# Spreading expert weights over partitions: SBUF-to-SBUF transfers in place of bf16 matmuls, in an eight-core decoder

## The chip, the cores and the metric

The kernel runs on all 8 cores of one Trainium2 chip. Each core computes 128 of the 1024 output rows (4 sequences of 256 tokens, two cores to a sequence), with no exchange between cores. The metric is device time in microseconds (us) of the slowest core; smaller is better. The time before is 100.66 us, the median of three runs (100.43 to 101.97).

## The reference

Two decoder layers on `x` (4, 256, 128): each is pre-norm attention, pre-norm cross attention to a context, and a pre-norm mixture of experts. The kernel calls these six stages A to F. The change is in stage C, the first mixture of experts, and in stage E, the second cross attention.

```python
# stage C: 16 experts of width 64, the best two of each token, and a shared expert
scores = softmax(xf @ Wg.T); wk, idx = top_k(scores, 2)
cw = sum(one_hot(idx, 16) * wk[..., None], axis=1)        # token x expert, two entries not zero
h  = u * silu(g)         where u, g = split(einsum('td,edh->teh', xf, W1))
z  = einsum('te,teh,ehd->td', cw, h, W2)
out = z + gated_mlp(xf @ Ws1) @ Ws2
...
# stage E: softmax(q k^T / 4) v with 8 channels a head and 16 heads; then the output projection
```

## The kernel before, in words

The program of every engine is written out by hand. `PLAN` is one list of steps in a fixed order; every engine walks it and emits those steps that it has a function for, so PLAN sets the order within each engine, and semaphores (`sem(...)`, with the count that `due(...)` works out) set the order between engines. `busy` steps (L475) are matmuls of zeros that keep TensorE occupied; `C.busy.5.2` is two of them into PSUM bank 5.

**Stage C.** The 256 tokens stand in the columns. There is one block for the shared expert (block 0) and eight blocks of two experts (128 hidden channels on the partitions). For each block, TensorE computes gate and up (`gu`, L689, into one of four PSUM banks), ScalarE the tanh (`th`, L887), and VectorE two products (`ga`, L1142, and `h`, L1147), which give `hT`. Expert blocks are then multiplied by the routing weight of their expert (`cwh`, L1159), and TensorE adds each block's down projection into bank 7 (`z`, L726). A fifth `gu` onwards waits for the `h` four blocks before it.

The routing weights come out as `cw`, tokens on partitions (L1133 on VectorE). What `cwh` needs is, for block b, a tile of 128 partitions x 256 tokens whose first 64 partitions hold the weight of expert 2b and whose last 64 that of expert 2b+1. Before, this goes so: GpSimd splits `cw` into three bf16 parts that add up to it (L420 to L429, five instructions); TensorE transposes them (`cwt`, L702) and ScalarE copies them to SBUF (`cwT`, L891); then, for every two blocks, TensorE multiplies with a 0/1 selector (`cb`, L714, two matmuls of 48 x 128 x 256) into PSUM, from where `cwh` reads. The selector and a bf16 identity are made once on ScalarE (L836, L948).

**Stage E.** Exponentials come in four pairs of heads' scores: ScalarE writes `p` (L868, one of 128 x 1024 for each pair), VectorE clips it (`pc`, L1071), and TensorE adds up the sums (`den`, ones times the exponentials) and the values (`pv`), both through L589. PLAN has `den` and `pv` of a pair together, pair by pair. `cross_sums` waits, in stage E, for the clips of all four pairs before the sums of the first.

SyncE (SP) issues every transfer: eleven loads at the start, then it waits for `out` and issues the store.

Of the kernel before, what the change touches and what calls it, by code (L numbers as in the profile page):

```python
# [38 lines left out]
CONSTS = [("iota", 16), ("share", NW), ("half", SHARERS), ("experts", EC), ("b_bq", 2), ("b_bk", 2),  # L39
# [89 lines left out]
for name in """  # L129
# [8 lines left out]
    C.th C.ga C.h C.th C.cwt C.cwT C.ga C.h C.gu C.cb C.cb C.ga C.h C.th C.gu C.cwh C.cwh C.z C.z C.cb C.ga C.th C.cwh C.z C.h C.cwh
    C.gu C.z C.ga C.th C.cb C.cwh C.z C.h C.cwh C.z C.ga C.cwh C.h C.z C.cwh C.z C.sum C.sum D.busy.1.8 D.stats D.aggr D.stats
    D.root D.aggr D.root D.xn D.xn D.turn D.xnT D.turn D.xnT1 D.qkv D.lift D.lift D.vp D.lift D.vs D.lift D.s1 D.lift D.s1 D.sm D.st  # L140
    D.stA D.sm0 D.ub D.mask D.mask D.mask D.ownx D.ownx D.o D.busy.3.2 D.o D.o D.o D.st2 D.o D.busy.3.3 D.st2 D.st2 D.st2 D.owno
    D.owno D.av D.busy.3.4 D.gv D.gv D.gv D.gr D.gv D.norm D.yi D.y E.busy.3.8 E.stats E.aggr E.root E.xn E.rb E.cen E.cen E.cen
    E.cen E.cen E.cen E.turn E.xnT E.q E.busy.3.2 E.qzA E.qzA E.s1 E.s1 E.mx E.s1 E.mx E.busy.3.2 E.cl E.mt E.busy.4.3 E.qdA E.s2
    E.mx E.p E.mx E.cl E.mt E.busy.1.2 E.qdV E.s2 E.p E.pc E.den E.p E.pv E.pc E.den E.pv E.p E.pc E.den E.pv E.pc E.den E.pv E.on
    E.on E.yi E.busy.4.1 E.y F.stats F.aggr F.root F.xnT F.lg F.gu F.gu F.route F.route F.pick F.pick F.nml F.pl F.pick F.pick
    F.weigh F.weigh F.gw F.gw F.tu F.th F.gw F.gw F.tu F.busy.6.6 F.h F.th F.ht F.h F.ht F.z F.hT F.z F.out F.hT
# [16 lines left out]
def bass_decoder_kernel(nc, x, ctxT, rows, wctx, packs, out):  # L163
    with ExitStack() as ctx:
# [192 lines left out]
        def _(pool):  # L357
# [91 lines left out]
            def group_root(stage, k):  # L449
# [11 lines left out]
        def _(pe):  # L461
# [234 lines left out]
            def turn_weights(stage, k):  # L696
                pe.wait_ge(sem("cw3"), due("cw3", "C"))
                pe.wait_ge(sem("pl"), due("pl", "C"))
                n = PARTS * EC
# [4 lines left out]

            def spread_weights(stage, k):

                if k == 0:
                    pe.wait_ge(sem("cwT"), due("cwT", "C"))
                    pe.wait_ge(sem("expert_set"), 1)
                elif k > 1:  # L710
# [688 lines left out]
```

## Time and profile before

| | |
|---|---|
| median of 3 runs | 100.66 us |
| the profiled execution, whole | 100.36 us |
| its span on the slowest core (core 3) | 98.5 us |
| spans of all cores | 96.5 to 98.5 us |
| TensorE busy | 81.8 us (83%) |
| VectorE busy | 59.6 us (61%) |
| ScalarE busy | 28.0 us (28%) |
| GpSimd busy | 19.0 us (19%) |
| DMA, all loads and the store | 5.15 MB, 17.9% of 16 engines' span |

The span is the time from a core's first instruction to its last; 1.9 us of the profiled execution lie outside it. Stage C takes the stretch from about 35.3 to 51 us, stage D from 51 to 66, E from 66 to 87.5, F the rest. "Idle before, releaser" in a row is how long the engine stood still before the instruction and who ended that. A matmul with fp32 operands leaves two records, so a row's count is twice the instructions for those.

### The profile page before, as it was taken

The page shows a single profiled execution, that of the slowest core. Times are in us where ns is not written, and L with a number is a line of the kernel's source. Part 1 is how long each engine was busy: PE and PEld are TensorE (multiplying, and loading weights), DVE is VectorE, ACT ScalarE, POOL GpSimd, SP SyncE. Part 2 cuts the span into 40 slices and gives each one's busy share as a digit, 9 for nine tenths or more (in the row PEclk, how much of TensorE's full clock was granted, in tenths as well). Part 3 has the DMA queues.
Part 4 walks back from the last instruction along what each step waited for, and adds up shares of the span by engine and source line. Part 5 has one row for each costly group of instructions (what it writes and reads, how often), then busy time and mean ns, then how long its engine had stood idle before and what let it go on. Part 6 is the DMA issues. An engine that isn't in the chain of part 4 may idle for free.

```text
span 98.5 us, 1936 instructions; the slowest of 8 cores (96.5 to 98.5 us)
## 1 busy us (share of the span) xinstructions
PE 81.8 (83%) x750; PEld 54.4 (55%) x750; DVE 59.6 (61%) x177; ACT 28.0 (28%) x69; POOL 19.0 (19%) x43
## 2 busy tenths in 40 slices
PE   5969997878799879999996899978978609989390
PEld 1328883554597468858871725444335309966070
DVE  1343837379559748879666689756297750168801
ACT  5114654102675116241101151001204860011320
POOL 7432008940000400400004027022000000001500
PEclk9999999999999999999999999999999985999965
DMA  2979999910000000000000000000000000000000
GB/s 47 207 207 234 344 301 323 344 67 3 0 0 7 0 0 0 0 7 0 0 0 0 0 3 7 0 0 0 0 0 3 0 0 7 7 0 0 0 0 27
DMA packets 1673, 5.28 MB, mean 54 GB/s; under 512 B 320, under 2 KB 928, under 8 KB 1536
## 3 DMA queue, kind: packets, MB, share of 16 engines
q1 hardware_dynamic: 1664, 5.15, 17.9%
q8 instruction: 6, 0.10, 0.4%
q14 instruction: 3, 0.02, 0.1%
HBM read 5.09 MB, written 0.07 MB: 52 GB/s over the span
## 4 chain that ended last, share of the span: by engine, by line
PE 56%; DVE 20%; ACT 7%; issue 5%; POOL 5%; DMA 3%; DVEq 0%; POOLq 0%
PE ps L689 8%; PE ps L475 5%; PE ps L589 5%; PE ps L726 5%; ACT pT L868 4%; DMA first<-x_dram 3%; POOL rstd L399 3%; DVE rden L1083 3%; PE ps L573 2%; PE ps L535 2%; PE ps L576 2%; PE ps L538 2%; PE ps L797 2%; PE ps L775 2%; PE ps L735 2%
## 5 line engine op out<-in xcount | busy, mean ns | idle before, releaser
L475 PE MATMUL ps<-idle_in 128*128 128x512 bf16 x72 | 20.9, 411 | 1.2 <-DVE idle_in L1292 1.2
L399 POOL TENSOR_TENSOR rstd<-mv,neghalf 128x1 f32<-128x1 f32 x10 | 5.4, 551 | 52.1 <-DVE mv L982 52.0
L475 PEld LDWEIGHTS ps<-idle_in 128*128 128x128 bf16 x72 | 7.3, 106 | 8.1 <-issue 3.1
L689 PE MATMUL ps<-xnT,pack 128*128 128x256 f32 x36 | 9.0, 387 | 0.0
L868 ACT ACTIVATE pT<-ps 128x1024 f32<-128x1024 f32 x8 | 7.8, 1022 | 3.5 <-PE ps L573 1.9
L825 ACT COPY xnT<-ps 128x128 f32<-128x128 f32 x6 | 1.6, 266 | 23.0 <-PE ps L468 15.4
L689 PEld LDWEIGHTS ps<-xnT,pack 128*128 128x128 f32 x36 | 6.5, 190 | 1.2 <-issue 0.2
L887 ACT ACTIVATE th<-ps 128x256 f32<-128x256 f32 x9 | 3.5, 384 | 9.5 <-PE ps L689 9.1
L1059 DVE TENSOR_REDUCE shift_E<-ps 128x4 f32<-128x1024 f32 x4 | 4.7, 1219 | 2.0 <-PE ps L538 2.0
L589 PE MATMUL ps<-pT,ones_e 128*32 128x128 f32 x64 | 3.4, 345 | 2.8 <-DVE pT L1071 2.8
L1083 DVE RECIPROCAL rden<-ps 128x128 f32<-128x128 f32 x3 | 2.9, 950 | 4.8 <-PE ps L589 4.8
L1059 DVE TENSOR_REDUCE shift_B<-ps 128x4 f32<-128x1024 f32 x4 | 4.6, 1217 | 1.5 <-PE ps L535 1.5
L726 PE MATMUL ps<-pack,hT 128*128 128x128 f32 x36 | 5.1, 283 | 0.0
L726 PEld LDWEIGHTS ps<-pack,hT 128*128 128x128 f32 x36 | 4.7, 191 | 0.6 <-DVE hT L1159 0.2
L1142 DVE SCALAR_TENSOR_TENSOR ga<-th,ps 128x256 f32<-128x256 f32 x9 | 3.7, 415 | 2.0 <-ACT th L887 2.0
L589 PEld LDWEIGHTS ps<-pT,ones_e 128*32 128x32 f32 x64 | 2.4, 138 | 3.2 <-issue 3.2
L468 PE MATMUL ps<-first,xn 128*128 128x128 f32 x9 | 2.9, 322 | 1.3 <-DVE xn L986 1.3
L535 PE MATMUL ps<-kC_B,qC_B 32*128 32x256 f32 x32 | 3.1, 393 | 0.9 <-DVE shift_B L1059 0.6
L468 PEld LDWEIGHTS ps<-first,xn 128*128 128x128 f32 x9 | 1.2, 139 | 4.7 <-DVE xn L986 4.6
L1147 DVE SCALAR_TENSOR_TENSOR hT<-ga,ps 128x256 f32<-128x256 f32 x9 | 3.8, 417 | 0.1
L413 POOL TENSOR_SCALAR kE<-kC_E,pack 128x256 f32<-128x256 f32 x4 | 3.6, 924 | 0.4 <-ACT kC_E L843 0.4
L1229 DVE TENSOR_TENSOR scm<-ps,pack 128x1024 f32<-128x1024 f32 x3 | 3.5, 1217 | 0.4 <-PE ps L775 0.4
(195 smaller groups left out, 150.7 us busy)
## 6 DMA issues: line engine op xcount, KB each, us to landing
pack<-pack_dram SPq DMA_DIRECT2D x1, 1736.0 KB, 12.4
pack<-pack_dram SPq DMA_DIRECT2D x1, 897.0 KB, 14.1
pack<-pack_dram SPq DMA_DIRECT2D x1, 772.0 KB, 15.6
pack<-pack_dram SPq DMA_DIRECT2D x2, 192.0 KB, 10.5
rows_sb<-rows_dram SPq DMA_DIRECT2D x1, 320.0 KB, 6.1
wctx_sb<-wctx_dram SPq DMA_DIRECT2D x1, 288.0 KB, 5.0
pack<-pack_dram SPq DMA_DIRECT2D x1, 257.5 KB, 4.2
first<-x_dram SPq DMA_DIRECT2D x1, 192.0 KB, 3.3
```

The lines of the kernel that those rows point to most:

```text
L399: G.tensor_tensor(rstd[:, k:k + 1], mv[:, k, 1:2], neghalf[:, 0:1], ALU.pow).then_inc(sem("rs"), 1)
L468: tr(ps[:, T_BANK[stage][k], 0:P], xn[:, k, :], ident).then_inc(sem(f"xt{k}"), 1)
L475: mm(ps[:, bank, :], idle_in[:, 0:P], idle_in[:, :], start=True, stop=True)
L535: last = mm(ps[:, S1_BANK["B"][r][g], T * SEQ:(T + 1) * SEQ], qC["B"][row_tile(g), T, r * P:(r + 1) * P], kC["B"][row_tile(g), T, :], star ...
L589: last = mm(ps[32 * c:32 * c + 32, banks[stage][k // pairs], 0:P], lhs(HEADS[stage] // QUADS * c + slot, slot, t), p, start=(k % pairs == ...
L689: last = mm(ps[:, k % 4, n * SEQ:(n + 1) * SEQ], lhs, xnT[:, :], start=True, stop=True)
L726: last = mm(ps[:, 7, t * DM:(t + 1) * DM], hT[:, k, t * P:(t + 1) * P], w, start=(k == 0 and t == 0), stop=(k == BLOCKS), skip_group_check ...
L868: A(pT[:, 2 * k:2 * k + 2, :], two_banks(*S2_BANK[stage][k]), ACT.Exp, scale=(DM // HEADS[stage]) ** -0.5).then_inc(sem("p"), 1)
L1059: V.tensor_reduce(o, scores, AX.X, ALU.max, negate=True).then_inc(sem("mx"), 1)
L1083: step_done(V.reciprocal(rden[:, u], ps[:, SUM_BANK[stage][u], 0:P]), "sums")
L1142: V.scalar_tensor_tensor(ga[:, k % 2], th[:, k % 3], 1.0, ps[:, k % 4, 0:SEQ], ALU.add, ALU.mult).then_inc(sem("ga"), 1)
L1147: V.scalar_tensor_tensor(hT[:, k], ga[:, k % 2], 0.5, ps[:, k % 4, SEQ:2 * SEQ], ALU.mult, ALU.mult).then_inc(sem("h"), 1)
```

## The change

Stage C: the split into parts, the selector, the bf16 identity and the eight selector matmuls are gone. TensorE transposes `cw` itself in fp32, ScalarE copies it to `cwT` (16 partitions x 256, fp32), and SyncE, waiting for that copy, issues eight transfers from SBUF to SBUF. Transfer b reads the two rows 2b and 2b+1 of `cwT`, each 64 times, and writes the 128 rows of `cwB[:, b]`, 1024 bytes each. `cwh` of block b waits for its own transfer. PLAN has `cwt` and `cwT` three blocks earlier than before, `cwh` of the first expert block one block earlier, and two more idle matmuls in C. Stage E: the sums of a pair wait for that pair's clip. Stage F: eleven idle matmuls in place of six.

```diff
-CONSTS = [("iota", 16), ("share", NW), ("half", SHARERS), ("experts", EC), ("b_bq", 2), ("b_bk", 2),
+CONSTS = [("iota", 16), ("share", NW), ("half", SHARERS), ("b_bq", 2), ("b_bk", 2),
...
-        cwT = sb("cwT", [PARTS * EC, SEQ], BF16)
+        cwT = sb("cwT", [EC, SEQ])
+        cwB = sb("cwB", [P, BLOCKS, SEQ])
...
+            sp.wait_ge(sem("cwT"), due("cwT", "C"))
+            for b in range(BLOCKS):
+                sp.dma_start(cwB[:, b, :], cwT[2 * b:2 * b + 2, :].unsqueeze(1).to_broadcast([2, KC, SEQ])).then_inc(sem(f"cwB{b}"), 16)
             sp.wait_ge(sem("out"), due("out", "F"))
             sp.dma_start(out, xo[:, :]).then_inc(sem("stored"), 16)
...
-            def weight_parts(stage, k):
...
-                    step_done(G.tensor_copy(cw3[:, :, 0], cw[:, :, :]), "weight")
...
                     ready = "p" if stage == "B" else "pc"
-                    pe.wait_ge(sem(ready), due(ready, stage))
+                    pe.wait_ge(sem(ready), due(ready, stage, k + 1))
...
-                pe.wait_ge(sem("cw3"), due("cw3", "C"))
+                pe.wait_ge(sem("cw"), due("cw", "C"))
                 pe.wait_ge(sem("pl"), due("pl", "C"))
...
-                    last = tr(o[0:n, t, :], cw3[:, t].rearrange("p i e -> p (i e)"), ident_bf[:, :])
+                    last = tr(ps[0:EC, 4, t * P:(t + 1) * P], cw[:, t, :], ident)
...
-            def spread_weights(stage, k):
...
-                    last = mm(ps[:, 5 + k % 2, n * SEQ:(n + 1) * SEQ], expert_sel[:, 2 * b:2 * b + 2, :].rearrange("p e h -> p (e h)"),
-                              cwT[:, :], start=True, stop=True)
...
-                copy(cwT[:, :].rearrange("p (t q) -> p t q", t=NT), bank_bf(4, NT)[0:PARTS * EC]).then_inc(sem("cwT"), 1)
+                copy(cwT[:, :], ps[0:EC, 4, 0:SEQ]).then_inc(sem("cwT"), 1)
...
-                dve.wait_ge(sem("cb"), due("cb", "C", k // 2 + 1))
-                V.tensor_tensor(hT[:, k + 1], hT[:, k + 1], ps[:, 5 + k // 2 % 2, k % 2 * SEQ:(k % 2 + 1) * SEQ],
+                dve.wait_ge(sem(f"cwB{k}"), 16)
+                V.tensor_tensor(hT[:, k + 1], hT[:, k + 1], cwB[:, k],
                                 ALU.mult).then_inc(sem("cwh"), 1)
```

TensorE's order in stage C before, from the fourth gate and up on (L689 `gu`, L702 `cwt`, L714 `cb`, L726 `z`, L475 idle matmuls, L468 the turns of stage D):

```order
L475 MATMUL ps<-idle_in 128x512 x2
L689 MATMUL ps<-xnT,pack 128x256 x4
L702 MATMUL ps<-ident_bf,cw 48x128 x2
L689 MATMUL ps<-xnT,pack 128x256 x2
L714 MATMUL ps<-cwT,expert_sel 128x256 x4
L689 MATMUL ps<-xnT,pack 128x256 x2
L726 MATMUL ps<-pack,hT 128x128 x4
L714 MATMUL ps<-cwT,expert_sel 128x256 x2
L726 MATMUL ps<-pack,hT 128x128 x2
L689 MATMUL ps<-xnT,pack 128x256 x2
```

The same place in the changed kernel (L452 idle, L666 `gu`, L677 `cwt`, L688 `z`):

```order
L452 MATMUL ps<-idle_in 128x512 x2
L677 MATMUL ps<-first,cw 16x128 x2
L666 MATMUL ps<-xnT,pack 128x256 x6
L452 MATMUL ps<-idle_in 128x512 x2
L688 MATMUL ps<-pack,hT 128x128 x2
L666 MATMUL ps<-xnT,pack 128x256 x2
L688 MATMUL ps<-pack,hT 128x128 x4
L666 MATMUL ps<-xnT,pack 128x256 x2
L688 MATMUL ps<-pack,hT 128x128 x10
L452 MATMUL ps<-idle_in 128x512 x8
```

The transposes of the weights stand two blocks of gate and up earlier, the selector matmuls are gone, and the last down projections stand in one row that ends the stage.

VectorE's order before, from the sixth `ga` on (L1142 `ga`, L1147 `h`, L1159 `cwh`, L1165 the stage's sum):

```order
L1142 SCALAR_TENSOR_TENSOR ga<-th,ps 128x256
L1147 SCALAR_TENSOR_TENSOR hT<-ga,ps 128x256
L1159 TENSOR_TENSOR hT<-hT,ps 128x256 x2
L1142 SCALAR_TENSOR_TENSOR ga<-th,ps 128x256
L1159 TENSOR_TENSOR hT<-hT,ps 128x256
L1147 SCALAR_TENSOR_TENSOR hT<-ga,ps 128x256
```

The changed kernel from the fifth `ga` on (L1096 `ga`, L1101 `h`, L1113 `cwh`, L1119 the sum):

```order
L1096 SCALAR_TENSOR_TENSOR ga<-th,ps 128x256
L1101 SCALAR_TENSOR_TENSOR hT<-ga,ps 128x256
L1113 TENSOR_TENSOR hT<-hT,cwB 128x256
L1096 SCALAR_TENSOR_TENSOR ga<-th,ps 128x256
L1101 SCALAR_TENSOR_TENSOR hT<-ga,ps 128x256
L1113 TENSOR_TENSOR hT<-hT,cwB 128x256
L1096 SCALAR_TENSOR_TENSOR ga<-th,ps 128x256
L1101 SCALAR_TENSOR_TENSOR hT<-ga,ps 128x256
L1113 TENSOR_TENSOR hT<-hT,cwB 128x256 x2
```

The first `cwh` now stands after the fifth `h`, so the sixth `ga` and all that follows it on VectorE is queued behind the first transfer.

SyncE's order in the changed kernel, from its last loads on:

```order
L340 DMA pack<-pack_dram 128x3472
L340 DMA pack<-pack_dram 128x1794
L340 DMA pack<-pack_dram 128x384
L340 DMA pack<-pack_dram 128x1544
L343 DMA cwB<-cwT 128x1x256 x8
L345 DMA out_dram<-xo 128x128
```

The eight transfers stand between the loads and the store, all on one queue.

## Rows read from the trace of the kernel before

**Rows 1.** Cores: span and mean granted TensorE clock.

```profile
core 0: 96.5 us, clock 0.998
core 3: 98.5 us, clock 0.961
```

**Rows 2.** Chain that ended last, stage C's end: start us, us, what.

```profile
40.73 1.73 PE ps L689 x8
...
48.83 2.09 PE ps L726 x16
50.92 0.02 issue
50.95 0.04 DVE xs L1165
```

**Rows 3.** Busy time by stretch, stage C; columns named in the first row.

```profile
core 3: us, PE busy (x) PEld busy (x) DVE busy (x) ACT busy (x) POOL busy (x), PEclk, DMA share, GB/s
38.00:41.00 3.00, 3.00 (x17) 2.59 (x16) 2.92 (x13) 0.89 (x3) 1.09 (x5) 1.00 0.00 0
44.00:47.00 3.00, 3.00 (x21) 2.35 (x19) 2.74 (x8) 0.55 (x2) 0.00 (x0) 1.00 0.00 0
```

**Rows 4.** Timeline of stage C: start us, us, engine, line, operation [idle before].

```profile
39.17 0.37 DVE L1133 SCALAR_TENSOR_TENSOR cw<-pl,rsl,sel 128x16 f32<-128x16 f32 x2
42.78 0.35 ACT L891 COPY cwT<-ps 48x256 bf16<-48x256 bf16 x1
49.72 0.42 DVE L1159 TENSOR_TENSOR hT<-hT,ps 128x256 f32<-128x256 f32 x1
```

**Rows 5.** Chain that ended last: matmul pieces of the weights, idle matmuls, and a turn.

```profile
34.37 0.34 PE ps L468
...
40.30 0.43 PE ps L475 x2
...
42.46 0.22 PE ps L702 x2
...
43.74 0.54 PE ps L714 x4
...
46.23 0.32 PE ps L714 x2
...
48.51 0.32 PE ps L714 x2
```

**Rows 6.** DMA issues of the page: KB each, median us from issue to landing.

```profile
out_dram<-xo SPq DMA_DIRECT2D x1, 64.0 KB, 1.6
```

**Rows 7.** DMA queue over 16:20 us: packets, MB, share of 16 engines.

```profile
q1 hardware_dynamic: 339, 1.32, 93.5%
```

**Rows 8.** Busy time by stretch (columns as in rows 3), around the end of the loads.

```profile
19.00:20.00 1.00, 0.94 (x16) 0.97 (x18) 0.00 (x0) 0.00 (x0) 1.00 (x2) 1.00 0.80 335
```

**Rows 9.** Timeline around stage D's start, TensorE alone.

```profile
50.74 1.89 PE L475 MATMUL ps<-idle_in 128*128 128x512 bf16 x8
52.94 0.33 PE L468 MATMUL ps<-first,xn 128*128 128x128 f32 x1 [0.31 <-DVE xn L986]
54.27 0.67 PE L751 MATMUL ps<-xnT,pack 128*128 128x256 f32 x2 [0.48 <-DVE xnT L991]
```

**Rows 10.** Timeline of stage E's exponentials, clips, sums and values.

```profile
77.04 0.69 DVE L1071 TENSOR_SCALAR pT<-pT 128x1024 f32<-128x1024 f32 x1
77.15 1.15 PE L576 MATMUL ps<-qS_E,kC_E 32*128 32x256 f32 x16 [0.35 <-ACT pT L868]
...
80.30 0.69 DVE L1071 TENSOR_SCALAR pT<-pT 128x1024 f32<-128x1024 f32 x1 [0.22 <-ACT pT L868]
81.14 1.08 PE L589 MATMUL ps<-pT,ones_e 128*32 128x128 f32 x16 [2.84 <-DVE pT L1071]
...
85.57 0.63 PE L589 MATMUL ps<-pT,ve 128*32 128x128 f32 x16
85.82 0.96 DVE L1083 RECIPROCAL rden<-ps 128x128 f32<-128x128 f32 x1 [4.83 <-PE ps L589]
```

**Rows 11.** Busy time by stretch (columns as in rows 3), stage E's end.

```profile
81.00:84.00 3.00, 2.86 (x56) 2.90 (x60) 0.00 (x0) 0.00 (x0) 0.00 (x0) 0.50 0.03 5
84.00:86.00 2.00, 2.00 (x80) 1.93 (x72) 0.18 (x1) 0.00 (x0) 0.00 (x0) 1.00 0.03 8
```

**Rows 12.** Stage F's last projection on core 3, then core 0: ns min/median/max, starts.

```profile
L735 PE MATMUL ps<-pack,hTF x8: 421/421/533, 94.1 to 95.7; 128*128 128x128 f32 x8
...
L735 PE MATMUL ps<-pack,hTF x8: 275/275/377, 93.1 to 94.0; 128*128 128x128 f32 x8
```

More of the change, by code:

```diff
@@ L51 @@
 ROWS = ["a_bo", "b_bv", "b_bo", "e_bv", "e_bo"]
-PARTS = 3
 PAIRS = 4
@@ L138 @@
[L138 to L145, printed above, removed]
@@ L146 @@
-    F.weigh F.weigh F.gw F.gw F.tu F.th F.gw F.gw F.tu F.busy.6.6 F.h F.th F.ht F.h F.ht F.z F.hT F.z F.out F.hT
+    B.ks B.on B.p B.on B.pv B.den B.den B.pv B.on B.clear B.yi B.yi B.y B.on C.stats C.aggr B.y C.busy.6.7 C.root C.stats C.aggr
+    C.root C.xn C.xn C.turn C.xs C.xnT C.xs C.turn C.xnT1 C.lg C.route C.gu C.th C.gu C.busy.5.2 C.route C.pl C.gu C.th C.ga C.pick
+    C.h C.pick C.pick C.weigh C.gu C.z C.th C.ga C.weigh C.h C.busy.5.2 C.cwt C.th C.cwT C.ga C.h C.gu C.th C.ga C.h C.gu C.th C.ga
@@ new lines @@
+    C.h C.gu C.cwh C.th C.busy.5.2 C.z C.ga C.h C.cwh C.gu C.th C.z C.ga C.h C.cwh C.z C.gu C.th C.cwh C.ga C.h C.cwh C.z C.z C.ga
+    C.h C.cwh C.z C.cwh C.z C.cwh C.z C.sum C.sum D.busy.1.8 D.stats D.aggr D.stats D.root D.aggr D.root D.xn D.xn D.turn D.xnT
+    D.turn D.xnT1 D.qkv D.lift D.lift D.vp D.lift D.vs D.lift D.s1 D.lift D.s1 D.sm D.st D.stA D.sm0 D.ub D.mask D.mask D.mask
+    D.ownx D.ownx D.o D.busy.3.2 D.o D.o D.o D.st2 D.o D.busy.3.3 D.st2 D.st2 D.st2 D.owno D.owno D.av D.busy.3.4 D.gv D.gv D.gv
@@ new lines @@
+    D.gr D.gv D.norm D.yi D.y E.busy.3.8 E.stats E.aggr E.root E.xn E.rb E.cen E.cen E.cen E.cen E.cen E.cen E.turn E.xnT E.q
+    E.busy.3.2 E.qzA E.qzA E.s1 E.s1 E.mx E.s1 E.mx E.busy.3.2 E.cl E.mt E.busy.4.3 E.qdA E.s2 E.mx E.p E.mx E.cl E.mt E.busy.1.2
+    E.qdV E.s2 E.p E.pc E.den E.p E.pv E.pc E.den E.pv E.p E.pc E.den E.pv E.pc E.den E.pv E.on E.on E.yi E.busy.4.1 E.y F.stats
+    F.aggr F.root F.xnT F.lg F.gu F.gu F.route F.route F.pick F.pick F.nml F.pl F.pick F.pick F.weigh F.weigh F.gw F.gw F.tu F.th
@@ L147 @@
+    F.gw F.gw F.tu F.busy.6.11 F.h F.th F.ht F.h F.ht F.z F.hT F.z F.out F.hT
 """.split():
@@ L696, in turn_weights @@
             def turn_weights(stage, k):
-                pe.wait_ge(sem("cw3"), due("cw3", "C"))
+                pe.wait_ge(sem("cw"), due("cw", "C"))
                 pe.wait_ge(sem("pl"), due("pl", "C"))
-                n = PARTS * EC
-                o = bank_bf(4, NT)
                 for t in range(NT):
-                    last = tr(o[0:n, t, :], cw3[:, t].rearrange("p i e -> p (i e)"), ident_bf[:, :])
+                    last = tr(ps[0:EC, 4, t * P:(t + 1) * P], cw[:, t, :], ident)
                 last.then_inc(sem("cwt"), 1)
-            def spread_weights(stage, k):
[L707 to L710, printed above, removed]
-                    pe.wait_ge(sem("cwh"), due("cwh", "C", 2 * (k - 1)))
-                for n in range(2):
-                    b = 2 * k + n
-                    last = mm(ps[:, 5 + k % 2, n * SEQ:(n + 1) * SEQ], expert_sel[:, 2 * b:2 * b + 2, :].rearrange("p e h -> p (e h)"),
-                              cwT[:, :], start=True, stop=True)
-                last.then_inc(sem("cb"), 1)
             def down(stage, k):
@@ L809, in _ @@
                     "s2": scores_exp, "pv": cross_values, "den": cross_sums, "yi": residual_in, "y": project_out, "lg": logits, "gu": gate_up, "ht": turn_hidden,
-                    "z": down, "cwt": turn_weights, "cb": spread_weights, "st": retention_state, "av": head_average,
+                    "z": down, "cwt": turn_weights, "st": retention_state, "av": head_average,
                     ("B", "q"): cross_queries, ("E", "q"): cross_queries,
@@ L830, in stream_copy @@
                 copy(xs[:, k], stream("C", k)).then_inc(sem("xs"), 1)
-            def selectors(stage, k):
-                rows, n, width = expert_sel.shape
-                act.wait_ge(sem("pack0_in"), 16)
-                copy(expert_sel[:, :, :], W["experts"][0:rows].unsqueeze(2).to_broadcast([rows, n, width])).then_inc(sem("expert_set"), 1)
             def keys_copy(stage, k):
@@ L946, in _ @@
                     ("D", "vs"): retention_values_lift, ("D", "stA"): state_copy, ("D", "sm"): first_scores, ("D", "vp"): first_values}
-            act.wait_ge(sem("x_in"), 16)
-            copy(ident_bf[:, :], ident).then_inc(sem("idbf_set"), 1)
             for do, stage, k in order(todo):
```

28 lines of the change are left out of this document (3 added, 25 removed).

## The prediction

> **What bounds the kernel now.** I read the spans of the cores first: core 3 takes 98.5 us at a mean clock of 0.961, core 0 96.5 us at 0.998 [rows 1]. So the sum is made on core 3, and the 2.0 us between the two are a matter of TensorE's clock. The profiled execution took 100.36 us, 0.3 us under the median of the three runs, 100.66; I make the sum against 100.36 and the comparison against 100.66.
>
> Then the chain that ended last through stage C: from 40.73 to 50.92 it is TensorE work alone, down to the sum on VectorE at 50.95 [rows 2]. The busy time by stretch says the same: TensorE is busy for 3.00 of 3.00 us while VectorE has 2.74 to 2.92 [rows 3]. Nothing in C waits for the routing weights. They are ready on VectorE at 39.54 (39.17 and 0.37), are copied to SBUF at 42.78 to 43.13 after the split and the transposes, and the last `cwh` starts at 49.72 [rows 4]. C is bound by TensorE, with VectorE close behind.
>
> Stage E ends otherwise. In the timeline there, TensorE has nothing to do from 78.30 (77.15 and 1.15) to 81.14: it waits 2.84 us for the last of the four clips, which starts at 80.30 and takes 0.69 [rows 10]. Only then does it start on all 128 sum and value matmuls. The reciprocal starts at 85.82. The granted clock is 0.50 from 81 to 84 and 1.00 from 84 to 86 [rows 11]: after the wait, the first groups run at 1.2 GHz in place of 2.4 GHz, a first group of 16 records taking 1.08 us and the last 0.63 [rows 10].
>
> **What stage C loses on TensorE.** The selector matmuls are three pieces of the chain, 0.54, 0.32 and 0.32 us, 1.18 in all [rows 5]. Added are two idle matmuls, 0.43 (the same piece stands at 40.30), and the transposes become fp32: two of them, each at 0.34 as the turn at 34.37 or less when they follow each other, 0.50 for the 0.22 they take now. Sum: -1.18 + 0.43 + 0.28 = -0.45 us, if the weights arrive in time. The five GpSimd instructions and ScalarE's two casts are off the chain and count nothing; what hides them now is the work of the blocks that run before the first `cwh`.
>
> **What the transfers cost.** TensorE comes to the transposes at 40.73 (the idle piece at 40.30 and 0.43), they take 0.50, ScalarE's copy 0.35 as now [rows 4, 5], and with 0.1 for the hand-overs SyncE issues the first transfer at 41.7. What each has to move: 128 rows of 1024 bytes, 0.131 MB; eight of them 1.049 MB. The fixed part is read from the store at the end, the only transfer on a quiet queue: 64 KB land 1.6 us after the issue [rows 6], of which moving 64 KB on 16 engines takes 0.2 to 0.4. I take 1.2 us, paid once, since the eight are issued one behind the other.
>
> For the moving itself no row shows a transfer from SBUF to SBUF, so the price is bound from both sides.
> - Low end: all 16 engines at the rate of the loads. Over 16 to 20 us they moved 1.32 MB at a share of 93.5% [rows 7]: 1.32 / (0.935 x 16 x 4 us) = 22.1 GB/s for an engine. 1.049 MB then take 3.0 us.
> - Middle: two engines. Every transfer of the trace has 96 or 128 rows outermost on both sides, shared evenly. A new one has 128 rows outermost on the side it writes but two on the side it reads (two rows, each read 64 times). An even split that both sides allow gives two shares, and every transfer would use the same two engines: 1.049 / (2 x 22.1 GB/s) = 23.7 us.
> - High end: the source gives only as much as one engine takes. All bytes of a transfer come out of two neighbouring partitions, and no row shows neighbours giving more than one engine's rate. The best rate of an engine is in 19 to 20 us, 335 GB/s at a share of 0.80 [rows 8]: 26.2 GB/s. That is 40.0 us; at 22.1 GB/s it is 47.4.
>
> I take 40.0 us, the high end at the best rate, because it holds however many engines take part: the reads meet at the source in each case, and 16 engines reading two rows are further from any row of the trace than one engine reading one. Both ends stay for the range.
>
> Two pages bear on it. The Trainium skill, "DMA: Bandwidth & Descriptors", section "Why a DMA increments its semaphore by 16 and not by 1", says that a transfer runs on the largest number of engines up to 16 that divides the outermost dimension of both sides, here two; no row shows such a shape. The Trainium skill, "SBUF — State Buffer", section "Door 1: The DMA port swizzle", has groups of partitions behind ports of about 27.2 GB/s each, and rows 2b and 2b+1 lie in one group; by it the moving would take 38.5 us and the sum be 1.5 us lower. Both speak against this change.
>
> **Where the stall goes.** The last transfer lands at 41.7 + 1.2 + 40.0 = 82.9. Behind it are its `cwh`, 0.42 [rows 4], and the last block's two down matmuls, 1.0 us at 1.2 GHz (four such, at 421 ns a record, take from 94.1 to about 96.1 in stage F [rows 12]). With 0.05 for hand-overs the stage's sum starts at 84.4 where it started at 50.95 [rows 2]: +33.4 us. On VectorE, `cwh` of the first block stands ahead of the sixth `ga`, so gate and up of later blocks wait as well; they are done long before the last transfer and cost nothing beyond it. The down projections wait in PLAN's order for their `cwh`. The store on SyncE is queued behind the transfers, but is due later anyway.
>
> **Stage D after a cold stretch.** TensorE is nearly idle for tens of microseconds and starts D at 1.2 GHz; a wait of 2.84 us was enough in E [rows 10, 11]. The eight idle matmuls at C's end, 1.89 us now, take 3.8; the first turn, which started at 52.94, about 2.0 after C's end, stands behind them [rows 9] and is 1.6 late. The projections at 54.27 may run slow in part. I take +1.7, between 0 and 3. Should the clock not have fallen, it is 0.
>
> **Stage E.** With a wait for each pair's own clip, the first six groups of 16 records run from 78.30 on. At 0.44 each (the groups at full clock start 0.44 apart) they need 2.6 us, held up by the third clip until about 81.0; then the fourth clip is there too. The sums of the last pair start at 81.14 in place of those of the first, and the reciprocal follows 0.69 later (0.63 and 0.06), at 81.83 for 85.82 [rows 10]: -4.0 us. At half clock throughout it would be -3.6. The wait of 2.84 us is gone, so the clock should stay up.
>
> **Stage F.** Five more idle matmuls, 1.07 us, fit into the stretch in which TensorE waits for the hidden layer. They cost nothing, and gain where they keep the clock: the last projection goes at 421 ns a record on core 3 and 275 on core 0 [rows 12], about 2.0 us against 1.0. I take -0.5, half of it.
>
> **Sum.** 100.36 + 33.4 (C) + 1.7 (D) - 4.0 (E) - 0.5 (F) = 131.0 us.
>
> **The rivals.**
> - Two engines, each at its own rate (the middle bound): the source has room for both. 23.7 in place of 40.0 us, C +17.1: 114.7 us. For it speaks that no row shows a limit other than the engines' own; against it that both engines read neighbouring rows. Chance 0.28.
> - Hidden, the other side: 16 engines, no limit at the source. The first lands at 43.3 and the last, some 3.0 to 3.5 us later, by 46.8, before the last `cwh` wants it, and C is 0.45 shorter: 100.36 - 0.45 - 4.0 - 0.5 = 95.4 us. For it speaks every row of a transfer so far, all of them spread over 16; against it the source of two rows. It decides from here: C may grow by 4.5 us before the gain in E and F is used up, so the last transfer must land by about 54.8, 12 us for the eight, which is 87 GB/s or four engines' rate. Chance 0.17.
> - Between the two, some four to eight shares or a source that gives several engines' rate: 98 to 112 us. Chance 0.09, of which 0.03 within 2%.
> - Slower than the forecast by a lower rate: the source gives 22.1 GB/s, 47.4 us, sum 138.4; or less. Chance of over 139: 0.03.
>
> The forecast has 0.43, its own range being 126 to 139 us.
>
> **How the numbers follow.** Slower than 100.66 by over 2% (about what a measurement of this kernel can tell from no change) is the forecast, the two-engine case, the slow tail and most of the cases between: 0.43 + 0.28 + 0.03 + 0.06 = 0.80. Within 2%: 0.03. Faster: 0.17. The range leaves out the hidden case and the tail and reaches from 104 to 139 us.
>
> **What would show it.** In the changed kernel's profile the DMA line must be busy from about 42 us on, with 26 GB/s in it for some 40 us (44 GB/s for 24 us in the two-engine case, over 200 for 3 to 4 us in the hidden one); its share of 16 engines must be about 0.12 if two engines carry it, near 1 if 16 do. Each transfer's landing must come 5.0 us after the one before (3.0, or 0.5). VectorE's `cwh` must name the transfer as what it waited for, and the granted clock must be 0.50 where C ends. In E, TensorE's wait for the clips must shrink from 2.84 us to some tenths, and the reciprocal must start 4 us closer to the last clip. The prediction is wrong if the eight transfers land within 12 us.

## The result, and the profile of the changed kernel

The changed kernel takes 129.38 us, the median of four runs (129.21 to 129.54), against 100.55 for the kernel before beside it: a ratio of 1.289, with a 95% interval of 1.285 to 1.293. It is slower by 29%. The profiled execution took 129.54 us and its slowest core is core 6, so I compare core 6 with core 3 of before [rows 1]. In some executions of the kernels below the cores of one half of the chip ran at a lower clock and took longer; the times told here leave those out. The spans first (columns as in rows 1):

```profile
core 3: 126.3 us, clock 0.838
...
core 5: 126.2 us, clock 0.851
core 6: 127.8 us, clock 0.840
```

All cores are 28 to 31 us longer, and the mean clock has fallen from 0.961 to 0.84. The page shows where, here for core 0, whose span is the same 127.8 us, in 40 slices of 3.2 us (clock in tenths, busy share of the DMA engines, GB/s):

```profile
PEclk9999999999999995555555555556999999999999
DMA  4999891000000011111111111000000000000000
GB/s 113 162 319 320 294 325 66 0 0 5 0 0 5 18 26 25 29 26 26 30 26 25 34 26 26 12 0 0 3 5 0 0 0 3 0 5 0 0 0 26
```

From the 15th slice to the 25th, 25 to 34 GB/s run at a share near one tenth, and from the 16th to the 27th TensorE stands at the low of its two clock levels (0.50, 1.2 GHz). The window from 50 to 70 us gives the queue (packets, MB, share of 16 engines):

```profile
q1 hardware_dynamic: 533, 0.54, 11.5%
```

11.5% of 16 engines is 1.84 engines: two carry it. Over 20 us that is 36.8 us of engine time for 533 packets, nearly all of 1 KB: 69 ns for each. Who waits for it, in the view of waits (us in total, times, longest):

```profile
DVE hT L1113 <- DMA cwB<-cwT: 32.8, 8, 5.1
...
PE ps L688 <- DVE hT L1113: 26.6, 8, 4.7
```

The timeline of stage C, where [rows 4] stood before:

```profile
41.25 0.36 ACT L847 COPY cwT<-ps 16x256 f32<-16x256 f32 x1 [0.71 <-PE ps L677]
...
41.63 29.04 SPq L343 DMA_DIRECT2D cwB<-cwT  x8
...
48.49 0.42 DVE L1113 TENSOR_TENSOR hT<-hT,cwB 128x256 f32<-128x256 f32 x1 [5.09 <-DMA cwB<-cwT]
...
53.80 0.42 DVE L1113 TENSOR_TENSOR hT<-hT,cwB 128x256 f32<-128x256 f32 x1 [4.09 <-DMA cwB<-cwT]
```

The other six `cwh` follow at 58.69, 63.53, 68.72, 73.19, 78.14 and 82.30: on average 4.83 us apart, (82.30 - 48.49) / 7, which is 131 KB / 4.83 us = 27.1 GB/s on average. The chain that ended last shows the end of the stage, where [rows 2] stood:

```profile
45.49 5.30 SPq L343
...
65.67 16.53 DMA cwB<-cwT
...
82.30 0.44 DVE hT L1113
...
82.78 1.22 PE ps L688 x4
84.00 3.41 PE ps L452 x8
87.41 0.44 PE ps L445 x2
```

SyncE's own time stands in it because its queue holds it: two transfers are issued within 1.3 us, the third takes 2.53, and from the fourth on each issue takes 4.8 to 5.3 us, as long as one transfer moves. The stage's sum starts at 84.03, the first turn of stage D at 87.20 and its projections at 88.31 [rows 9]:

```profile
84.03 0.49 DVE L1119 TENSOR_TENSOR xs<-ps,xs 128x128 f32<-128x128 f32 x2 [1.31 <-PE ps L688]
...
87.20 0.63 PE L445 MATMUL ps<-first,xn 128*128 128x128 f32 x2
...
88.31 0.67 PE L713 MATMUL ps<-xnT,pack 128*128 128x256 f32 x2 [0.47 <-DVE xnT L945]
...
99.36 0.49 PE L612 MATMUL ps<-pack,oT 128*128 128x128 f32 x2 [0.72 <-DVE oT L1236]
```

The last of these rows is stage D's output projection; before, the same one started at 65.31. Stages E and F, where [rows 10, 12] stood:

```profile
112.28 0.64 PE L566 MATMUL ps<-pT,ones_e 128*32 128x128 f32 x16
...
114.35 0.69 DVE L1025 TENSOR_SCALAR pT<-pT 128x1024 f32<-128x1024 f32 x1 [0.22 <-ACT pT L824]
...
115.55 0.62 PE L566 MATMUL ps<-pT,ve 128*32 128x128 f32 x16
115.81 0.96 DVE L1037 RECIPROCAL rden<-ps 128x128 f32<-128x128 f32 x1 [0.77 <-PE ps L566]
...
124.11 1.16 PE L697 MATMUL ps<-pack,hTF 128*128 128x128 f32 x8
...
125.62 0.35 SPq L345 DMA_DIRECT2D out_dram<-xo  x1
```

The sums start beside the clips and the reciprocal follows the start of the last clip by 1.46 us where it took 5.52. Clock and busy time by stretch (columns as in rows 3):

```profile
48.00:52.00 4.00, 2.93 (x8) 2.03 (x8) 1.17 (x3) 0.06 (x1) 0.00 (x0) 0.50 0.11 26
86.00:90.00 4.00, 3.52 (x16) 2.19 (x14) 1.55 (x4) 0.27 (x1) 0.11 (x1) 0.77 0.00 0
...
112.00:116.00 4.00, 4.00 (x136) 3.31 (x128) 2.28 (x4) 1.94 (x2) 0.00 (x0) 1.00 0.02 4
```

**Where the time went**, from one of these marks to the next. The marks of before are 50.95 (the sum), 65.31 (D's output projection), 85.82 (the reciprocal) and 96.52 (the issue of the store):

| stretch | before, core 3 | after, core 6 | difference | forecast |
|---|---|---|---|---|
| to stage C's sum | 50.95 | 84.03 | +33.08 | +33.4 |
| sum to D's output projection | 14.36 | 15.33 | +0.97 | +1.7 |
| to the reciprocal of E | 20.51 | 16.45 | -4.06 | -4.0 |
| to the issue of the store | 10.70 | 9.81 | -0.89 | -0.5 |
| sum | | | +29.10 | +30.6 |

The whole execution grew by 129.54 - 100.36 = 29.18 us.

### The profile page after: what moved, and what is told of

Same layout as the page of the kernel before. It is cut to its first block, busy times and chain, and to the rows that moved or that the text cites. A ratio compares the mean times of both kernels' runs of the same rounds, so it can differ in the third digit from the quotient of the medians.

```text
span 127.8 us, 1926 instructions; the slowest of 8 cores (126.2 to 127.8 us)
## 1 busy us (share of the span) xinstructions
PE 88.1 (69%) x741; PEld 57.6 (45%) x749; DVE 60.3 (47%) x177; ACT 26.9 (21%) x67; POOL 17.9 (14%) x38
## 4 chain that ended last, share of the span: by engine, by line
PE 39%; SPq 19%; DVE 15%; DMA 13%; ACT 6%; issue 4%; POOL 2%; DVEq 0%; POOLq 0%
SPq L343 19%; DMA cwB<-cwT 13%; PE ps L452 10%; PE ps L666 3%; PE ps L566 3%; DVE rden L1037 2%; PE ps L550 2%; PE ps L512 2%; PE ps L553 2%; PE ps L515 2%; PE ps L759 2%; ACT pT L824 2%; PE ps L445 2%; PE ps L688 1%; POOL rstd L391 1%
## 5 line engine op out<-in xcount | busy, mean ns | idle before, releaser
L688 PE MATMUL ps<-pack,hT 128*128 128x128 f32 x36 | 10.4, 440 | 26.6 <-DVE hT L1113 26.6
L452 PE MATMUL ps<-idle_in 128*128 128x512 bf16 x71 | 22.7, 447 | 1.7 <-DVE idle_in L1246 1.2
L688 PEld LDWEIGHTS ps<-pack,hT 128*128 128x128 f32 x36 | 8.0, 307 | 30.0 <-DVE hT L1113 30.0
L1113 DVE TENSOR_TENSOR hT<-hT,cwB 128x256 f32<-128x256 f32 x8 | 3.4, 425 | 32.8 <-DMA cwB<-cwT 32.8
L452 PEld LDWEIGHTS ps<-idle_in 128*128 128x128 bf16 x79 | 8.4, 111 | 9.9 <-issue 4.7
L666 PE MATMUL ps<-xnT,pack 128*128 128x256 f32 x36 | 10.4, 438 | 0.0
L824 ACT ACTIVATE pT<-ps 128x1024 f32<-128x1024 f32 x8 | 7.8, 1024 | 3.5 <-PE ps L550 1.9
L666 PEld LDWEIGHTS ps<-xnT,pack 128*128 128x128 f32 x36 | 7.6, 222 | 1.1
L1096 DVE SCALAR_TENSOR_TENSOR ga<-th,ps 128x256 f32<-128x256 f32 x9 | 3.7, 415 | 1.4 <-ACT th L843 1.4
L1101 DVE SCALAR_TENSOR_TENSOR hT<-ga,ps 128x256 f32<-128x256 f32 x9 | 3.8, 420 | 0.2
L515 PE MATMUL ps<-kE,qC_E 32*128 32x512 f32 x16 | 3.1, 624 | 0.6 <-DVE shift_E L1013 0.6
L1025 DVE TENSOR_SCALAR pT<-pT 128x1024 f32<-128x1024 f32 x4 | 2.8, 694 | 1.3 <-ACT pT L824 1.3
```

The source lines that it names most:

```text
L452: mm(ps[:, bank, :], idle_in[:, 0:P], idle_in[:, :], start=True, stop=True)
L515: last = mm(ps[:, S1_BANK["E"][r][g], :], qC["E"][row_tile(g), r, :], kE[row_tile(g), r].rearrange("p a n -> p (a n)"), start=True, stop=True)
L666: last = mm(ps[:, k % 4, n * SEQ:(n + 1) * SEQ], lhs, xnT[:, :], start=True, stop=True)
L688: last = mm(ps[:, 7, t * DM:(t + 1) * DM], hT[:, k, t * P:(t + 1) * P], w, start=(k == 0 and t == 0), stop=(k == BLOCKS), skip_group_check ...
L824: A(pT[:, 2 * k:2 * k + 2, :], two_banks(*S2_BANK[stage][k]), ACT.Exp, scale=(DM // HEADS[stage]) ** -0.5).then_inc(sem("p"), 1)
```

## The experiments

All are edits of the kernel before or of the changed kernel. Of a long line, a diff shows the changed part alone.

### The matmul side alone

What are the edits of E and F worth without the transfers? The first kernel has both on the kernel before, the second leaves out the one of F.

```diff
-                    pe.wait_ge(sem(ready), due(ready, stage))
+                    pe.wait_ge(sem(ready), due(ready, stage, k + 1))
...
-    F.gw F.gw F.tu F.busy.6.6 F.h F.th
+    F.gw F.gw F.tu F.busy.6.11 F.h F.th
```

> The kernel before with the two small edits of the change alone: each pair's sums wait for their own clip, and eleven idle matmuls in stage F in place of six; stage C keeps its selector matmuls. If the sum is right (E -4.0, F -0.5 to -1.0, nothing else), 100.6 - 4.5 to -5.0 = 95.6 to 96.1 us, and TensorE's wait before the sums in E shrinks from 2.8 us to under 0.5. Rival: the E gain in the changed kernel came with its cold and late stage C, and here the reciprocal waits for something else: above 98.5 us.

> The kernel before with the wait for each pair's own clip alone, six idle matmuls in F. Tells E from F. If E is worth 4.0 us by itself: 96.6 us. If the five idle matmuls of F hold the clock for the last projection, this run is 0.5 to 1.0 us slower than the one with both, its last projection at 421 ns a record; if they do nothing, the two are the same.

Both edits: 95.76 us (95.58 to 95.88) against 100.38, ratio 0.954 (0.949 to 0.958). The wait alone: 95.77 us (95.74 to 95.80), ratio 0.953 (0.948 to 0.959). So this version beats the kernel before by 4.6 us, and the gain is stage E's; the five idle matmuls of F, expected to bring 0.5 us or more, don't show in the whole time. With both edits the clock is 0.997 to 1.0 on every core. In E the first sums start 0.27 us after the start of the second clip, and the reciprocal starts at 81.77 where it started at 85.82 [rows 10]:

```profile
77.97 0.69 DVE L1071 TENSOR_SCALAR pT<-pT 128x1024 f32<-128x1024 f32 x1 [0.22 <-ACT pT L868]
78.24 0.64 PE L589 MATMUL ps<-pT,ones_e 128*32 128x128 f32 x16
...
80.31 0.69 DVE L1071 TENSOR_SCALAR pT<-pT 128x1024 f32<-128x1024 f32 x1 [0.22 <-ACT pT L868]
...
81.77 0.96 DVE L1083 RECIPROCAL rden<-ps 128x128 f32<-128x128 f32 x1 [0.77 <-PE ps L589]
```

### The two source rows in one group of partitions, or apart

What limits a transfer: its two engines, or the place that they read? In the changed kernel the rows are 2b and 2b+1. Here they are b and b+8, and in a third kernel r and r+2 within four neighbouring partitions; the columns of the router's weight are permuted so that each row holds the expert that its block wants.

```diff
-cwT[2 * b:2 * b + 2, :].unsqueeze(1).to_broadcast([2, KC, SEQ])
+cwT[b:b + 9:8, :].unsqueeze(1).to_broadcast([2, KC, SEQ])
```

> The changed kernel, with the experts' order in the router weights laid out so that the two rows that a transfer reads stand eight partitions apart, not next to each other; the result is the same function. Still two rows outermost, so still two engines. Theory A (neighbouring rows share one way out of SBUF, 26 GB/s for both engines): the way is no longer shared, each engine goes at its own rate, a packet of 1024 bytes in 42 to 46 ns in place of 73, a transfer in 2.7 to 2.9 us, all eight in 22 to 24: C 16 to 18 us shorter, 111 to 114 us. Theory B (a transfer from SBUF to SBUF costs an engine 80 ns a packet wherever it reads): no change, 129 us.

111.84 us, ratio 1.113 (1.106 to 1.120). The queue over 46 to 56 us, and the eight `cwh` (ns min/median/max, first and last start):

```profile
q1 hardware_dynamic: 480, 0.48, 13.6%
...
L1113 DVE TENSOR_TENSOR hT<-hT,cwB x8: 424/426/426, 45.5 to 64.5; 128x256 f32<-128x256 f32 x8
```

0.136 x 16 x 10 us / 480 = 45 ns for a packet, against 69. The share is that of 2.2 engines; I read it as the same two, busy without a gap, whose packets overlap a little. The `cwh` come 2.71 us apart (45.54 to 64.53, seven intervals): 48.4 GB/s, 24.2 for each engine. What is written, and where, is the same as in the changed kernel, so the writing side isn't the limit.

```diff
+                r = b // 2 * 4 + b % 2
-cwT[2 * b:2 * b + 2, :]
+cwT[r:r + 3:2, :]
```

> The changed kernel with the experts' order laid out so that the two rows that a transfer reads stand two partitions apart, inside one group of four (0 and 2, 1 and 3, 4 and 6, ...). Eight apart gave 111.8 us. If what is shared is a way out for four neighbouring partitions, two apart is no better than next to each other: 129 us, 73 ns a packet. If only partitions next to each other get in each other's way, it is 112 us, 46 ns a packet.

129.72 us, ratio 1.287 (1.276 to 1.299), with the `cwh` at 48.42 to 82.28, 4.84 us apart. Two rows that are not neighbours but lie in one group of four share as neighbours do; two rows eight apart don't share. The source sets the rate, not the engines and not the row.

That the groups are fixed ones, rows 0 to 3, 4 to 7 and so on, shows in the changed kernel itself. Its rate over 50 to 70 us, in slices of 0.5 us:

```profile
GB/s 25 27 27 25 25 25 27 37 35 27 27 25 25 27 27 25 25 25 25 25 29 25 25 25 25 27 41 37 35 25 27 27 25 25 27 25 27 25 27 25
```

It is 25.9 GB/s on average but for two bursts of 35 to 41, at 53.5 to 54.5 and at 63.0 to 64.5. There the second and the fourth transfer end (their `cwh` start at 53.80 and 63.53), and the next rows lie in another group: for a while one engine still reads the old group and the other already the new one. Where the third and the fifth end (58.69 and 68.72) the next rows lie in the same group, and no burst stands. The trace doesn't name a packet's row, so this is read from the times. Two engines in one group get 25.9 GB/s, then, hardly more than the 24.2 of one engine; the 27.1 between landings is the mean with the bursts in it.

### Sixteen engines on one row

```diff
-                sp.dma_start(cwB[:, b, :], cwT[2 * b:2 * b + 2, :].unsqueeze(1).to_broadcast([2, KC, SEQ])).then_inc(sem(f"cwB{b}"), 16)
+                for n in range(2):
+                    e = 2 * b + n
+                    sp.dma_start(cwB[n * KC:(n + 1) * KC, b, :], cwT[e:e + 1, :].unsqueeze(1).to_broadcast([1, KC, SEQ])).then_inc(sem(f"cwB{b}"), 16)
...
-                dve.wait_ge(sem(f"cwB{k}"), 16)
+                dve.wait_ge(sem(f"cwB{k}"), 32)
```

> The changed kernel with 16 transfers in place of eight, one for each expert: one row read 64 times, 64 partitions written, so that the outermost dimension with more than one step is 64 on both sides. The bytes are the same. Theory A (limit at the source, 26 GB/s out of one group of neighbouring rows): up to 16 engines read one row and get no more than 26 GB/s together: 2.5 us a transfer, 40 us for all, 127 to 130 us. Theory C (the limit is that two engines carry it): the transfers spread over 16 engines and take 3 to 8 us in all, 96 to 100 us.

120.95 us, ratio 1.204 (1.197 to 1.211), between the two expectations. The stretch from 44 to 48 us (columns as in rows 3), then rate and queue over 46 to 56:

```profile
44.00:48.00 4.00, 0.14 (x1) 0.00 (x0) 0.00 (x0) 0.13 (x1) 0.00 (x0) 1.00 0.79 28
...
GB/s 25 25 20 29 37 16 37 29 25 25 20 41 21 25 25 25 41 16 37 29 20 29 49 119 119 78 25 29 37 16 37 25 29 29 16 37 21 33 25 33
...
q1 hardware_dynamic: 411, 0.34, 76.3%
```

The engines' busy share is 76.3%, twelve engines' worth, a packet takes 0.763 x 16 x 10 / 411 = 0.30 us on average, and from 44 to 48 us, while the first group is read, all of them together get 28 GB/s. The 119 GB/s stand at 51.5 to 52.5, where the second block's weights land (its `cwh` starts at 52.79) and the first group is done: I read them as engines that have gone on to the next groups while others still read the last, several groups at once. That some stray ahead would account for the 8 us less; the next kernel tests it. The theory of one group's limit holds, but its price for this kernel was too high, since it took the groups to be read strictly one after the other.

### Groups in turn

If a group is the limit, reading four at once should give nearly four times the rate. As the last kernel, but consecutive transfers take rows from four groups, by a permutation of the router's columns.

```diff
-cwT[e:e + 1, :]
+cwT[4 * (e % 4) + e // 4:4 * (e % 4) + e // 4 + 1, :]
```

> The kernel with one row each in 16 transfers, which took 121 us with packets of 465 ns on 16 engines, laid out so that transfers that follow each other read from four different groups of four partitions. If the limit is 26 GB/s for a group, transfers in flight together now draw on different groups, and the engines drift apart until several groups deliver at once: 50 to 100 GB/s, all done 10 to 20 us after the first, 100 to 112 us. If the limit is 26 GB/s for all reads of the queue together, it stays at 121 us or more.

103.47 us, ratio 1.027 (1.018 to 1.037). The page, in slices of 2.5 us, and a line of its timeline:

```profile
PEclk9999999999999999998599859999999999999999
...
GB/s 53 170 212 239 333 328 318 321 32 0 0 6 0 0 0 6 12 78 84 85 83 68 3 0 0 3 6 0 0 0 0 0 3 0 6 0 0 0 0 32
...
58.15 0.49 DVE L1121 TENSOR_TENSOR xs<-ps,xs 128x128 f32<-128x128 f32 x2 [0.99 <-PE ps L690]
```

78 to 85 GB/s, three times the changed kernel's, and the stage's sum, the last line, at 58.15 (84.03). From the same bytes, the same number of engines as the last kernel and another order of rows, 17.5 us. The last `cwh` starts at 56.74; the prediction had put the turning point at a last landing by about 54.8, and the kernel is still slower than before.

### By way of device memory

Can a spread through HBM be hidden? `cwT` is stored (16 KB) and read back, two blocks a transfer.

```diff
+            sp.dma_start(spare, cwT[:, :]).then_inc(sem("spare"), 16)
+            sp.wait_ge(sem("spare"), 16)
+            rows_of = spare.rearrange("(b n) q -> n b q", n=2)
...
+                    src = rows_of[n:n + 1, b:b + 2, :].to_broadcast([KC, 2, SEQ])
+                    sp.dma_start(cwB[n * KC:(n + 1) * KC, b:b + 2, :], src).then_inc(sem(f"cwB{b // 2}"), 16)
```

> The changed kernel with the weights stored once to HBM (16 KB) and spread from there, eight transfers of 64 outermost rows on both sides, two blocks each. The bytes written are the same 1.05 MB; the source is no longer two partitions of SBUF. If the source is the whole of it, the eight take about 5 us behind a store of 1.7 us: the last lands near 49 us, about where the last product wants it, and the kernel takes 95.5 to 97.5 us. If spreading 1 MB costs 20 us or more from any source, above 108 us.

102.45 us (101.89 to 102.86), ratio 1.015 (1.007 to 1.023): above the expected range by some 5 us. The rate is there, 142 to 184 GB/s over 46 to 52 us, but each transfer lands 3.1 us after its issue, and the first `cwh` stands ahead of the sixth `ga` on VectorE. On the slowest core, core 0 (the last line is its busy time over 48 to 50 us, columns as in rows 3):

```profile
47.92 0.42 DVE L1118 TENSOR_TENSOR hT<-hT,cwB 128x256 f32<-128x256 f32 x1 [3.40 <-DMA cwB<-spare_dram]
48.40 1.22 PE L693 MATMUL ps<-pack,hT 128*128 128x128 f32 x4 [3.04 <-DVE hT L1118]
...
49.41 1.91 PE L671 MATMUL ps<-xnT,pack 128*128 128x256 f32 x4
...
48.00:50.00 2.00, 1.60 (x6) 1.51 (x7) 1.93 (x6) 0.00 (x0) 0.00 (x0) 0.50 0.71 184
```

And on core 1:

```profile
46.65 0.43 DVE L1118 TENSOR_TENSOR hT<-hT,cwB 128x256 f32<-128x256 f32 x1 [3.66 <-DMA cwB<-spare_dram]
...
47.68 1.03 PE L671 MATMUL ps<-xnT,pack 128*128 128x256 f32 x4
```

A wait of 3 us is in both; on core 0 the clock falls too, to 0.50, a gate and up takes 1.91 us for 1.03, and the sum starts at 58.02 for 54.31. So a spread at this rate doesn't stay hidden either, with the order of this plan: the latency alone is longer than the blocks that stand ahead of the first `cwh`. That the order is to blame rather than the latency was not tried apart. This kernel and the one before it also carry the edit of stage E. Against the selector matmuls with that edit (ratio 0.954, where these have 1.015 and 1.027) the way through HBM costs some 6 us and the groups in turn some 7.

### TensorE kept busy in stage C

Is the dear start of D due to the clock? Sixteen to eighteen idle matmuls stand ahead of each down projection after the first.

```diff
-    C.h C.gu C.cwh C.th C.busy.5.2 C.z C.ga C.h C.cwh C.gu C.th C.z
+    C.h C.gu C.cwh C.th C.busy.5.2 C.busy.5.18 C.z C.ga C.h C.cwh C.gu C.th C.busy.5.16 C.z
```

> The changed kernel with 16 to 18 idle matmuls (3.4 to 3.8 us at full clock) ahead of each down projection of stage C but the first, in the time in which TensorE waits for the transfers. The transfers are not touched. If the half clock costs what the trace of the changed kernel shows, C's last projection gets 0.6 us shorter and D 1.0 us: 127.8 us. If the clock at the end of C does not matter: 129.4 us. If the idle matmuls hold up the projections: above 130 us.

129.32 us (129.15 to 129.48), where the changed kernel has 129.38. The parts did what was expected. On core 6, where the sum starts at 84.77:

```profile
84.02 0.71 PE L690 MATMUL ps<-pack,hT 128*128 128x128 f32 x4
...
88.08 0.67 PE L715 MATMUL ps<-xnT,pack 128*128 128x256 f32 x2 [0.47 <-DVE xnT L947]
```

The last down projections take 0.71 us for 1.22, and the stretch from the sum to D's projections 3.31 us for 4.28. But there the first transfer was issued at 42.87 for 41.63, 1.2 us later, and that took the gain of 1.5 back. To tell chance from cost I timed both kernels again on one chip.

> The kernel that keeps TensorE busy with 16 to 18 idle matmuls before each later down projection of stage C, timed again beside the changed kernel of the next run, on one chip. Theory A: the local gain of 1.5 us (0.5 on the last down projection, 1.0 on the start of D) reaches the end of the program: 1.2 to 1.8 us less than the changed kernel in this call. Rival B: the idle matmuls delay something elsewhere, and the two agree within 0.3 us.

> The changed kernel as it is, for the comparison with the run before it on the same chip: 129.2 to 129.6 us as in its first timing, a moving rate of 26 GB/s and transfers that land 5.0 us apart.

127.82 to 127.97 us against 128.61 to 129.86, in three runs each; by the middle ones 1.05 us, between the two expectations. The median span of a core is 125.4 against 126.4. The clock strip of the page of the first, over its whole length:

```profile
PEclk9999999999999999999999999999999999999999
```

From the first issue to the stage's sum the even cores take 41.9 us, in the changed kernel 42.4, and from the sum to D's output projection every core takes 14.36 us, give or take 0.01, as long as core 3 before, where the cores of the changed kernel, timed beside it, take 14.5 to 15.5 (0.6 more on average). The moment of the first issue differs by a microsecond from core to core (40.5 to 41.7 in the changed kernel), which is as much as the gain, so it needs several runs to be seen. So the clock costs 0.5 us at the end of C and 0.1 to 1.1 at the start of D: about 1.1 on the average core, of which 1.0 shows in the whole time, and 1.5 on core 6 of the first comparison. The rest of the loss is the transfers' own.

### The transfers alone

```diff
-                    pe.wait_ge(sem(ready), due(ready, stage, k + 1))
+                    pe.wait_ge(sem(ready), due(ready, stage))
...
-    F.gw F.gw F.tu F.busy.6.11 F.h F.th
+    F.gw F.gw F.tu F.busy.6.6 F.h F.th
```

> The changed kernel's stage C, with stages E and F as before: the sums of every pair wait for all four clips, and six idle matmuls stand in F. Theory A, the parts add up: C and D cost what they cost in the changed kernel, 33.1 and 1.0 us, and E and F give nothing back: 129.4 + 4.1 to 4.6 for E + 0 to 0.9 for F = 133.5 to 134.9 us. If the 0.9 us of F come from the idle matmuls, the upper half of this; if they come from the clock that stage E leaves behind, the time is the same and F's idle matmuls are not told apart, but E's reciprocal starts 5.5 us after the last clip in both cases. Rival B, stage E's gain is part of the recovery of the clock after the transfers: the time is 129 to 131 us.

133.69 and 135.06 us in two runs, where 133.5 to 134.9 was expected: the parts add up. The reciprocal starts at 119.92 on core 6, with 20.82 us from D's output projection to it where the changed kernel has 16.45. That line stands first; the last projection of F, on core 1 and then core 5, tells what the idle matmuls there do:

```profile
119.92 0.96 DVE L1037 RECIPROCAL rden<-ps 128x128 f32<-128x128 f32 x1 [5.13 <-PE ps L566]
...
127.05 1.98 PE L697 MATMUL ps<-pack,hTF 128*128 128x128 f32 x8
...
127.95 1.16 PE L697 MATMUL ps<-pack,hTF 128*128 128x128 f32 x8
```

With six idle matmuls this piece takes 1.16 to 2.03 us, by core, here and in the kernel before; with eleven it takes 1.16 on all eight cores of the changed kernel and of the first experiment. On cores where the clock would fall they save up to 0.87 us. In the changed kernel's table the 0.89 us of F are such a core's, core 3 of before; in the first experiment the whole time was the same with them and without, 95.76 and 95.77 us.

### Half the bytes

Bytes or pieces? The weights are kept and spread as bf16, which rounds them.

```diff
-        cwT = sb("cwT", [EC, SEQ])
-        cwB = sb("cwB", [P, BLOCKS, SEQ])
+        cwT = sb("cwT", [EC, SEQ], BF16)
+        cwB = sb("cwB", [P, BLOCKS, SEQ], BF16)
```

> The routing weights are kept and spread as bf16 (which rounds them), so the same 1024 pieces have 512 bytes each in place of 1024. Theory A, the group of partitions at the source gives about 26 GB/s whatever the size of a piece: the transfers land 2.5 us apart, 20 us are saved, 109 to 111 us. Rival B, each piece costs a fixed time (73 ns with two engines at it): landings stay 5.0 us apart, 129 us. A part of both, with 30 ns fixed for a piece: 3.6 us apart, about 118.

108.9 us, in a single run, with `cwh` 2.30 us apart:

```profile
45.49 0.42 DVE L1113 TENSOR_TENSOR hT<-hT,cwB 128x256 f32<-128x256 f32 x1 [2.51 <-DMA cwB<-cwT]
...
61.61 0.43 DVE L1113 TENSOR_TENSOR hT<-hT,cwB 128x256 f32<-128x256 f32 x1 [1.91 <-DMA cwB<-cwT]
```

65.5 KB / 2.30 us = 28.5 GB/s on average. The price is by bytes: half of them take 2.30 us for 4.83, and the stage's sum starts at 63.36 for 84.03.

## Why the prediction was right, and where its steps were off

The time was forecast at 131.0 and came at 129.38; the direction, the place and the mechanism, two engines held back by the source that they share, were as forecast. Several steps were mis-sized, and some of their errors cancelled. By its steps:

- **The limit at the source, held.** The choice of the high end was the step that carried the forecast, against a two-engine case at 114.7. Two engines do carry each transfer, and rows eight apart bring the kernel to 111.84, near that rival: so the rival lacked only the shared source. No row of the kernel before showed such a source, though; the choice had a chance of 0.43. The rule of the Trainium skill, "DMA: Bandwidth & Descriptors", section "Why a DMA increments its semaphore by 16 and not by 1", that two outermost rows give two engines, agrees with the trace (1.84 engines' worth of time).
- **The two terms of the transfer's price, both off, in opposite directions.** The moving was put at 26.2 GB/s, one engine's best rate, 40.0 us; by the landings it is 8 x 4.83 = 38.6 us. "The source gives only as much as one engine takes" is nearly so: one engine alone takes 24.2, two in one group get 25.9, which would have been 40.5 us for the eight. What the step left out are the passages from one group to the next, where the two engines read apart; they make the mean 27.1 and the moving 1.9 us shorter. The Trainium skill, "SBUF — State Buffer", section "Door 1: The DMA port swizzle", has 27.2 GB/s for a group. By it, as an estimate, the moving is 38.5 us. The measured rates inside a group are 25.9 GB/s with two engines and 28 with sixteen, on either side of it, so that its 38.5 us meet the 38.6 is partly luck. The fixed part, read from the store as 1.2 us, is 2.0 (6.86 us from issue to the first `cwh`, less 4.83; 1.98 in the same way with half the bytes). Together 40.7 us from the first issue to the last `cwh` where 41.2 were forecast: closer than either term.
- **"It holds however many engines take part", only in part.** Sixteen engines on a group have its rate, but over a train of transfers they stray to the next group: 120.95 us and not 129.
- **The issue at 41.7 and the sum at 84.4:** 41.63 and 84.03. The two down matmuls at the end took 1.2 us for 1.0. The 0.45 us saved on TensorE (its terms add up to 0.47) don't show, as forecast for a late landing.
- **Stage D, mis-sized.** Forecast +1.7, of which 1.6 on the first turn; +0.97. The turn starts 3.17 us after the sum where it was 1.99, so 1.2 late, and the projections after it lost nothing. The eight idle matmuls ahead of the turn were put at 3.8 us at 1.2 GHz and took 3.41. With TensorE kept busy the 0.97 go entirely: their cause is the clock.
- **Stage E, as forecast:** -4.06 for -4.0. In the kernel before, where no other edit stands beside it, the whole time falls by 4.6 us; in the profile with both edits the reciprocal is 4.05 earlier and the last projection of F 0.87 shorter (1.16 us on core 7, the slowest there, 2.03 on core 3 before).
- **Stage F, mis-sized.** -0.89 for -0.5. Half of the gain was taken, because it was unsure whether five matmuls hold the clock; they do, on every core, and what they bring where the clock had fallen, as on core 3, is the whole difference from 2.03 to 1.16 us.

The sum of the parts was 1.5 us too high: 0.3 in C, 0.7 in D, 0.1 in E and 0.4 in F.

## What to carry to other kernels

To copy a few rows of SBUF to many partitions, ask what the source can give before counting engines: here one group of four partitions gave 26 to 28 GB/s, to two engines as to sixteen, so 1 MB took 39 us, while a selector matmul of TensorE did the same work for 1.2 us of TensorE time. If it must be a transfer, spread it over more engines and have rows of different groups in flight together, which was worth 26 us here; and count the time to the first landing beside the moving, 2 us here and some 3 by way of HBM, and the cold clock behind the wait as well. A change that bundles a good edit with a bad one should be taken apart: the wait for each pair's own clip was worth 4.6 us and lay hidden under 33.

## What the runs showed that was not expected

- SyncE is held by its own queue: two of these transfers are issued at 0.5 to 0.7 us each, the third in 2.5, and the following at the pace at which they move, 4.8 to 5.3 us. A transfer queued behind the eight would be issued 29 us after the first (here only the store is, and it is due later).
- The stage's length hardly varies once the transfers set it: from issue to sum, 42.4 us on each even core of the changed kernel and 41.9 on the odd ones; why even and odd cores differ was not looked into. The scatter between cores, about 1 us, is in the stages ahead of it and behind it.
- On the way through HBM, TensorE waited 3.04 us on core 0 and 3.31 us on core 1 of the same run; the clock fell on core 0 and not on core 1. The stage's sum started 3.7 us later on core 0, of which 1.5 us were there when its first transfer from HBM was issued (44.20 for 42.69).
